# First block of a two-layer graph network: one-hots built four chunks at a time in bf16, places 128 wide, groups of rows handled between the table steps

**Trace summary.** How to read it: one execution, slowest core, us unless ns; L and a number is a source line. 1 busy time by engine, 2 the same in 40 slices (tenths; PEclk the granted TensorE clock), 3 DMA queues, 4 the chain that set the end, 5 groups by cost and what they waited for, 6 DMA issues and landing times. The chain is left out here.

```text
span 3239.2 us, 60605 instructions
## 1 busy us (share of the span) xinstructions
PE 2906.8 (90%) x16427; PEld 2431.8 (75%) x16427; DVE 2557.8 (79%) x6373; ACT 2050.9 (63%) x3083; POOL 2071.3 (64%) x1615
## 2 busy tenths in 40 slices
PE   8223359999999999799999999999879999999999
PEld 2122258888888888688888888888768888888888
DVE  9899968888888888699999999999934444544444
ACT  0256557777776777599999999999833333333333
POOL 0122257777777776588888888888655555555553
PEclk9999999999999999899999999999989999999999
DMA  3399988888888886699999999999789999999996
GB/s 134 150 372 418 416 245 214 213 217 220 214 216 216 216 217 174 217 328 331 330 328 330 330 327 325 331 328 329 271 239 286 288 288 291 286 287 287 287 289 206
DMA packets 304977, 890.18 MB, mean 275 GB/s; under 512 B 67209, under 2 KB 67707, under 8 KB 304922
## 3 DMA queue, kind: packets, MB, share of 16 engines
q1 hardware_dynamic: 189082, 681.53, 60.6%
q0 software_dynamic: 115840, 208.01, 27.0%
HBM read 652.74 MB, written 307.71 MB: 297 GB/s over the span
## 5 line engine op out<-in xcount | busy, mean ns | idle before, releaser
L842 POOL DMA_INDIRECT gathered<-H,idx x826 | 1155.2, 1399 | 515.7 <-issue 245.5
L1230 PE MATMUL out<-Whi,ahi 128*128 128x512 f32 x2832 | 778.6, 397 | 10.0 <-ACT out L925 3.0
L916 ACT ACTIVATE ahi<-agg 128x1024 fp32r<-128x1024 f32 x354 | 360.9, 1019 | 642.6 <-PE agg L1221 642.6
L1230 PE MATMUL out<-Wlo,ahi 128*128 128x512 f32 x2832 | 760.0, 390 | 0.0
L1230 PE MATMUL out<-Whi,alo 128*128 128x512 f32 x2832 | 739.2, 390 | 0.1
L1230 PEld LDWEIGHTS out<-Wlo,ahi 128*128 128x128 f32 x2832 | 532.5, 188 | 115.7
L1230 PEld LDWEIGHTS out<-Whi,alo 128*128 128x128 f32 x2832 | 531.5, 188 | 110.9 <-DVE alo L1041 0.5
L1230 PEld LDWEIGHTS out<-Whi,ahi 128*128 128x128 f32 x2832 | 509.3, 189 | 119.3 <-ACT out L925 26.8
L1033 DVE TENSOR_TENSOR vlo<-gathered,vhi 128x512 fp32r<-128x512 f32 x354 | 242.7, 686 | 317.4 <-ACT vhi L910 317.4
L925 ACT ACTIVATE out<-vec,sqrt_deg 128x512 f32<-128x512 f32 x708 | 457.9, 681 | 14.7 <-PEq L750 8.1
L1041 DVE TENSOR_TENSOR alo<-agg,ahi 128x1024 fp32r<-128x1024 f32 x354 | 428.4, 1210 | 24.6 <-ACT ahi L916 24.4
(11 more groups left out here) (162 smaller groups left out, 3755.0 us busy)
## 6 DMA issues: line engine op xcount, KB each, us to landing
gathered<-H SPq DMA_DIRECT2D x351, 512.0 KB, 6.2
H<-ho SPq DMA_DIRECT2D x250, 512.0 KB, 4.5
x<-in_x_dram SPq DMA_DIRECT2D x165, 512.0 KB, 7.0
X<-x SPq DMA_DIRECT2D x117, 512.0 KB, 8.9
x<-X SPq DMA_DIRECT2D x117, 512.0 KB, 7.5
out_dram<-conv SPq DMA_DIRECT2D x117, 512.0 KB, 9.3
H<-x SPq DMA_DIRECT2D x48, 512.0 KB, 9.6
gathered<-H,idx POOLq DMA_INDIRECT x826, 5.7
```

What stands on the lines that cost most here:

```text
L842: pool.indirect_dma_start(rows, None, H[q][0:end, :], bass.IndirectOffsetOnAxis(ap=idx[p.slot(4)][:, c:c + 1], axis=0), bounds_check=end - ...
L916: nc.scalar.activation(Ahi[p.slot(2)][:, :], Agg[p.slot(2)][:, :], ACT.Copy)\
L1230: m = nc.tensor.matmul(Out[2 * p.slot(2) + j][:, :], a[p.slot(2)][:, c:c + P], w[q][:, f, :], start=False, stop=stop and f == KD - 1, skip ...
```

**Timings so far.**

| | before |
|---|---|
| median of 3 runs | 3242.31 us |
| profiled execution, and its span | 3241.1 us, 3239.2 us |
| PE, DVE, ACT, POOL busy over the span | 2906.8, 2557.8, 2050.9, 2071.3 us |
| DVE busy, 0 to 440 us | 397.28 us |
| DMA share and rate, 30 to 88 us | 0.12, 27 GB/s |
| DMA share, 88 to 100 us | 0.00 |
| DMA share, 130 to 140 us; 170 to 180 us | 1.04; 1.00 |
| granted clock of TensorE, 0 to 440 us | 1.00 |

**Task.**

```python
# x: (30000, 512) f32; src, dst: 30000 int32 edges, sorted by dst
def conv(h, W, b):                      # graph convolution with self-loops
    deg  = segment_sum(1, dst) + 1
    dinv = rsqrt(deg)
    return segment_sum((h @ W)[src] * dinv[src] * dinv[dst], dst) + (h @ W) * dinv**2 + b

h = relu(layernorm(x))
r = h
h = gelu(layer_norm(conv(h, W1, b1), g1, be1))
h = layer_norm(conv(h, W2, b2), g2, be2)
x = x + gelu(h + r)
x = x + conv(relu(layernorm(x)), W3, b3)
```

**Change tried.** The count one-hots of four chunks are made by one `tensor_tensor` each for the low and the high part, in bf16, with the four chunks innermost; TensorE multiplies each of the four, with strides of four elements. A place is split into its low seven bits (one-hot 128 wide, four at a time, three buffers) and its third, which goes into `vals_by`: the edge's four values, kept for the third that the place lies in and zero for the others. All 59 groups but the early 7 were behind the table steps; now `more()` puts a group at 11 points between them, and the places follow behind the other groups, three batches of four behind each. The epsilon step of a group moves behind its places.

```diff
         win_int = sb("win_int", [P, WINDOW], I32)
-        edge_vals = sb("edge_vals", [P, 3, NPAIR, 4], BF16)
+        edge_vals = sb("edge_vals", [P, NPAIR, 3, 4], BF16)
         halves = gathered[:, 10:12, :].rearrange("p k d -> p (k d)").bitcast(BF16)
-        oh_place = [halves[:, u * WINDOW:(u + 1) * WINDOW] for u in range(4)]
-        placeb = halves[:, 4 * WINDOW:5 * WINDOW]
+        oh_place = [halves[:, u * 4 * P:(u + 1) * 4 * P].rearrange("p (j m) -> p j m", m=4) for u in range(3)]
         scratch_f = gathered[:, 4:10, :].rearrange("p k d -> p (k d)")
         scr = [scratch_f[:, k * WINDOW:(k + 1) * WINDOW] for k in range(8)]
-        edge_place = scr[4][:, 0:3 * NPAIR].rearrange("p (c n) -> p c n", c=3)
+        NPL = -(-3 * NPAIR // 4) * 4
+        vals_by = scratch_f[:, 0:18 * NPAIR].bitcast(BF16).rearrange("p (n v) -> p n v", v=12)
+        place_b = scratch_f[:, 18 * NPAIR:18 * NPAIR + NPL // 2].bitcast(BF16)
+        third = scratch_f[:, 20 * NPAIR:23 * NPAIR]
+        place_i, place_lo = (t[:, :, :].rearrange("p h j -> p (h j)")[:, 0:3 * NPAIR] for t in (ints, ints2))
         fl = scratch_f[:, 3 * D:4 * D].rearrange("p (h j) -> p h j", h=2)
-        lo_t = sb("lo_t", [P, NC])
-        hi_t = sb("hi_t", [P, NC])
+        lo_t, hi_t = sb("lo_t", [P, NPAIR]), sb("hi_t", [P, NPAIR])
         sq, deg, spare = (s[:, 0:NTE] for s in scr[4:7])
-        oh_lo = [sb(f"oh_lo{u}", [P, P], BF16) for u in range(4)]
-        oh_hi = [sb(f"oh_hi{u}", [P, NTE], BF16) for u in range(4)]
+        NB = -(-NC // 4)
+        col4 = sb("col4", [P, 2 * P, 4], BF16)
+        lo_b, hi_b = sb("lo_b", [P, 4 * NB], BF16), sb("hi_b", [P, 4 * NB], BF16)
+        hot = scratch_f.bitcast(BF16)
+        oh_lo = [hot[:, u * 4 * P:(u + 1) * 4 * P].rearrange("p (j m) -> p j m", m=4) for u in range(4)]
+        oh_hi = [hot[:, 16 * P + u * 4 * NTE:16 * P + (u + 1) * 4 * NTE].rearrange("p (j m) -> p j m", m=4)
+                 for u in range(4)]
         pair_deg = sb("pair_deg", [P, NPAIR])
...
                 link(nc.vector.tensor_scalar(after[:, :], col[:, 0:P], row[:, 0:1], None, ALU.is_lt))
-                nc.vector.tensor_scalar(placeb[:, :], col_i[:, :], -HALF, None, ALU.add)
+                nc.vector.tensor_copy(col4[:, :, :], col[:, :].unsqueeze(2).broadcast_to([P, 2 * P, 4]))
                 nc.vector.tensor_scalar(row[:, 3:4], row[:, 0:1], -2.0 * P, None, ALU.mult)
...
                 dve.wait_ge(turned, 1)
-                nc.vector.tensor_copy(hi_t[:, :], bank[0][:, 0:NC])
-                link(nc.vector.tensor_copy(lo_t[:, :], bank[1][:, 0:NC]))
+                if NC < 4 * NB:
+                    nc.vector.memset(hi_b[:, NC:4 * NB], -1.0)
+                    nc.vector.memset(lo_b[:, NC:4 * NB], -1.0)
+                nc.vector.tensor_copy(hi_b[:, 0:NC], bank[0][:, 0:NC])
+                link(nc.vector.tensor_copy(lo_b[:, 0:NC], bank[1][:, 0:NC]))
                 def one_hot(t, known):
                     if known is None or known >= TURNS:
                         dve.wait_ge(hot_used, t.n - TURNS + 1)
-                    nc.vector.tensor_scalar(oh_lo[t.u][:, :], colb[:, 0:P], lo_t[:, bass.ds(t.n, 1)], None,
-                                            ALU.is_equal).then_inc(hot_made, 1)
-                    nc.vector.tensor_scalar(oh_hi[t.u][:, :], colb[:, 0:NTE], hi_t[:, bass.ds(t.n, 1)], None,
-                                            ALU.is_equal).then_inc(hot_made, 1)
-                run_pairs(dve, NC, one_hot, 2)
-                dve.wait_ge(hot_used, NC)
+                    for hots, wide, value in ((oh_lo, P, lo_b), (oh_hi, NTE, hi_b)):
+                        nc.vector.tensor_tensor(hots[t.u], value[:, bass.ds(t.n * 4, 4)].unsqueeze(1)
+                                                .broadcast_to([P, wide, 4]), col4[:, 0:wide, :], ALU.is_equal)\
+                            .then_inc(hot_made, 1)
+                run_pairs(dve, NB, one_hot, 2)
+                dve.wait_ge(hot_used, NB)
                 nc.vector.tensor_copy(deg[:, :], bank[2][:, 0:NTE])
...
-                def x_var(g):
+                def x_aggr(g):
                     k = 2 * len(GROUPS[g])
...
                     m.then_inc(xa_done, 1)
+                def x_var(g):
+                    k = 2 * len(GROUPS[g])
                     dve.wait_ge(xa_done, g + 1)
...
-                def x_group(g):
+                def x_group(g, batches=()):
                     if g < len(GROUPS):
...
                     if g < len(GROUPS):
-                        x_var(g)
+                        x_aggr(g)
                     if 2 <= g < len(WK) + 2:
                         low_weights(g - 2)
+                    for b in batches:
+                        place(b)
+                    if g < len(GROUPS):
+                        x_var(g)
...
                     x_group(g)
+                groups = iter(range(EARLY, len(GROUPS)))
+                def more():
+                    g = next(groups, None)
+                    if g is not None:
+                        x_group(g)
...
                 link(nc.vector.tensor_scalar(loc, wd, row[w, 3:4], None, ALU.add))
+                more()
                 nc.vector.tensor_copy(odd, win_int[w, :])
...
                 link(nc.vector.scalar_tensor_tensor(valid, loc, 2.0 * P, valid, ALU.is_lt, ALU.mult))
+                more()
                 link(nc.vector.memset(same[:, 0:1], 0.0))
...
                 link(nc.vector.reduce_sum(said[w, 1:2], same, mybir.AxisListType.X))
+                more()
                 link(nc.vector.reduce_sum(said[w, 0:1], valid, mybir.AxisListType.X))
...
                 nc.vector.tensor_scalar(loc, loc, 0.5, None, ALU.mult)
+                more()
                 link(nc.vector.tensor_tensor(valid, valid, left, ALU.subtract))
...
                     a, b, k = b, (rank1 if b is rank0 else rank0), 2 * k
+                    if k in (8, 64):
+                        more()
                 rank, room = a, b
...
                 nc.vector.tensor_tensor(said[w, 1:2], said[w, 1:2], verdict[w, 0:1], ALU.add).then_inc(said_made, 1)
+                more()
                 dve.wait_ge(summed, 1)
...
                 link(nc.vector.tensor_tensor(loc, loc, rank, ALU.add))
-                link(nc.vector.tensor_scalar(loc, loc, verdict[w, 0:1], -(HALF + 1.0), ALU.mult, ALU.add))
+                link(nc.vector.tensor_scalar(loc, loc, verdict[w, 0:1], -1.0, ALU.mult, ALU.add))
+                more()
                 link(nc.vector.tensor_scalar(win_int[w, :], win_src[w, :], 8, None, ALU.arith_shift_right))
...
+                more()
                 dve.wait_ge(win_turned, 1)
...
                     part = bank[c][:, 0:4 * NPAIR].rearrange("p (v n) -> p v n", v=4)
-                    nc.vector.tensor_copy(edge_place[:, c, :], part[:, 0, :])
-                    for v in range(3):
-                        nc.vector.tensor_copy(edge_vals[:, c, :, v], part[:, v + 1, :])
-                link(nc.vector.memset(edge_vals[:, :, :, 3], 1.0))
-                def place(n):
-                    p, c = n // 3, n % 3
-                    if n >= 4:
-                        dve.wait_ge(place_used, n - 3)
-                    nc.vector.tensor_scalar(oh_place[n % 4][:, :], placeb[:, :], edge_place[:, c, p:p + 1], None,
-                                            ALU.is_equal).then_inc(place_made, 1)
-                late = range(EARLY, len(GROUPS) + 1)
-                each = -(-3 * NPAIR // len(late))
+                    nc.vector.tensor_copy(place_i.rearrange("p (n c) -> p c n", c=3)[:, c, :], part[:, 0, :])
+                    link(nc.vector.tensor_copy(edge_vals[:, :, c, 0:3].rearrange("p n v -> p v n"), part[:, 1:4, :]))
+                more()
+                link(nc.vector.tensor_scalar(place_lo, place_i, P - 1, None, ALU.bitwise_and))
+                nc.vector.memset(edge_vals[:, :, :, 3:4], 1.0)
+                nc.vector.memset(place_b[:, 3 * NPAIR:NPL], -1.0)
+                link(nc.vector.tensor_copy(place_b[:, 0:3 * NPAIR], place_lo))
+                more()
+                link(nc.vector.tensor_scalar(place_lo, place_i, 7, None, ALU.arith_shift_right))
+                link(nc.vector.tensor_copy(third, place_lo))
+                for k in range(3):
+                    m = nc.vector.scalar_tensor_tensor(vals_by[:, :, 4 * k:4 * k + 4],
+                                                       third.unsqueeze(2).broadcast_to([P, 3 * NPAIR, 4]), float(k),
+                                                       edge_vals[:, :, :, :].rearrange("p n c v -> p (n c) v"),
+                                                       ALU.is_equal, ALU.mult)
+                link(m)
+                def place(b):
+                    if b >= 3:
+                        dve.wait_ge(place_used, b - 2)
+                    nc.vector.tensor_tensor(oh_place[b % 3], place_b[:, 4 * b:4 * b + 4].unsqueeze(1)
```

(38 more changed lines are left out.)

**Effect.** Change in run time: -1.7%.

The changed kernel took 3188.07 us (median of 4 runs, 3187.13 to 3189.51), the kernel before 3242.51 us beside it: 54.4 us less, ratio 0.9833 with an interval of 0.9816 to 0.985. The profiled execution took 3187.13 us, its span is 3185.2 us. 3190 us was forecast.

The account below looks back on a forecast made before the run. The first block was taken as bound by transfers, which wait for the degrees from VectorE's count one-hots; 3242 less 35 us for the count and 17 us for the table-step hole gave 3190 us, range 3178 to 3224.

Parts of the forecast that it names:

- 35 us for this: First block, count one-hots: four chunks in two bf16 instructions end the count phase 35 us earlier, so transfers restart earlier.
- 0.92 us for four chunks: Count one-hots on VectorE: 0.35 + 0.57 us for instructions of 512 and 944 columns, against 1.52 us before.
- The assumption on bf16: Count one-hots: bf16 halves the cost of a column, about 1.02 ns in float32.
- way to the other side: Count one-hots: broadcast bf16 at float32 rate, 1.68 us for four; degrees 10 us later, interleaving stalls; 3250 us, slower 0.04.
- VectorE fall behind the transfers: Edge-table steps, 140 to 170 us: 33 us of table steps can't be hidden quite, so 17 of 22 us won.
- 3.3 us of VectorE: Late groups of the first block: 4.9 us each, about 3.3 us without their seven places.
- 5.05 us: Late groups of the first block: transfers of one group, 2.1 MB at 415 GB/s, take 5.05 us.
- cheaper places save nothing: First block, 200 to 380 us: 354 place one-hots of 313 ns lie under transfers; cheaper ones save nothing by themselves.
- a few us, mostly hidden: First block: the wider layout and the extra table steps cost a few us, mostly hidden.
- second term: Edge-table steps, 140 to 170 us: groups set between them feed the queues and win 17 of 22 us unused.
- case in between: TensorE's strided reads hold each of 236 count products at the old pace; only 17 us remain, 3225 us; no chance given.

**Why the prediction was right in its sum, and where a step of it missed.**

The kernel was forecast at 3190 us, 52 us less, and took 3188.07 us, 54.4 us less.

**The main cause: the degrees come earlier, and with them the transfers.** In the kernel before, the transfers of x and H[0] stand still from the time that the ring of 14 buffers is full until the degrees are known (DMA share 0.00 from 88 to 100 us), and VectorE's one-hots for the count set that time. From then on the first block is bound by its transfers: from 200 to 320 us the DMA share was 1.02 before and 1.03 after (414 and 416 GB/s), while VectorE fell from 99% busy to 81%. With the count one-hots made four chunks of edges at a time and nothing else changed, the kernel took 3204.32 us instead of 3240.9: 36.6 us less, most of the 54.4 us of the whole change. In the changed kernel ScalarE's first rows for H[0] came at 75.9 us instead of 111.4. The forecast had 35 us for this, the trace 35.5. It was priced as 0.92 us for four chunks, from float32 rows and the assumption that bf16 halves the cost of a column; it was 0.895 us.

**The assumption on bf16 was the one that could have turned the sign.** Instructions of 512 and 944 columns took 417 and 641 ns. With the table of columns in float32 they took 690 and 1140 ns, and the kernel took 3246.81 us, slower than before. The forecast's way to the other side, 3250 us, was that case, with a stall of the interleaving added. The Trainium skill, on its page "VectorE: DVE Perf Modes", section "What auto-detection actually checks", says that a `tensor_tensor` takes its doubled rate if every tensor is 16-bit with a step of one; by that rule, all three in bf16 would halve the cost of a column and one in float32 would not. This case's traces agree: 224 ns for 432 more columns (641 less 417) in bf16, 450 ns (1140 less 690) with one operand in float32. They show too that the broadcast over the middle dimension, with runs of four elements, does no harm.

**Groups of rows handled between the table steps: right in mechanism, too small.** While VectorE worked out the places of the edges, the kernel before left some 22 us of transfers unused; the forecast took 17 of them as won. With the places left as they were, these groups brought VectorE's last step for the edge tables, the end of the first block's own work, from 391.0 to 371.0 us after the span's start, 20.0 us earlier; with the new places, whose steps are longer, from 398.9 to 374.9 us, 24.0 us earlier. The term was mis-sized because the forecast had VectorE fall behind the transfers there, but with the groups in place, from 90 to 160 us the DMA share was 1.00 or more in every window of 10 us. A group without places was taken at 3.3 us of VectorE, from a stretch in which VectorE also waited for transfers; back to back it takes 3.13 us. And the transfers beside a group were taken at 5.05 us, without the loads of weights that stand in the same queue (six of 256 KB from 100 to 160 us).

**The narrower places: the step that missed.** The forecast said that cheaper places save nothing, as they lie under transfers; that holds: with no group between the table steps VectorE was busy 90.45 us from 200 to 320 us instead of 118.25, and the block ended no earlier. It then called the wider layout and the extra table steps "a few us, mostly hidden", and its sum has nothing for them. The new layout makes the casts of the edge values 1.7 us long instead of 0.94, three times, and adds 4.7 us of value products and about 1.4 us for splitting the place, 8.4 us in all. At that last step they cost 7.9 us with no group between (391.0 to 398.9) and 3.9 us with groups between (371.0 to 374.9): about half was hidden. With everything changed but the places left as they were, the kernel took 3180.43 us, 60.5 us less than the kernel before, where the whole change has 54.4; some 3 us of this lead are a shorter way from there to the first product of the first convolution (21.5 us against 24.6), which no run ties to the places. The added work stands in two stretches of VectorE work without a group, behind which ScalarE had waited 6.02 and 5.71 us, and the DMA share fell to 0.81 and 0.78. Four more groups set into those stretches brought the share back to 1.03 and that step from 374.9 to 367.9 us; the products made twice brought it to 378.7 us. VectorE's idle time farther back is worth nothing to these steps, since it comes later.

**How the sum came out.** At VectorE's last table step: 33.8 us for the count batches and 20.0 us for the groups between, less 3.9 us for the places, 49.9 us together. The forecast's second term of 17 us stood for what was 20.0 - 3.9 = 16.1 us: an underrated gain and a cost left at nothing cancelled, and that the sum came within 2 us of the measured time is in this part luck. The remaining 4.5 us of the measured 54.4 lie on the way to the first product (0.3 us) and within the scatter of the later stages (2780.4 to 2784.5 us in eight profiles).

**TensorE's strided reads did not bind.** The forecast's case in between, 3225 us, was that TensorE's products for the count would keep their old pace of 0.38 us because of their strided reads; four of them fitted into 0.895 us, and VectorE had no idle time in front of its one-hots.

**What to carry to other kernels.**

When transfers bind a stretch, look for what holds them back at its start and for holes in its middle; work that lies under them was worth nothing here, however busy its engine looks (99%). Work set between such transfers is paid for where one piece is so long that the queues run down: 4.7 us added in one piece ended the block 3.8 us later, and four groups of rows set into the two long pieces, which left at most 2.4 us of them unbroken, ended it 7.0 us earlier. Before a change with several parts is taken whole, try each against the rest: here one part took back 3.9 of the 53.8 us that the others had won by the end of the block.

**What had not been expected of the hardware.**

The granted clock of TensorE fell to 0.50 (1.2 GHz) between 64 and 66 us, just behind the last count products of the changed kernel, and stayed there until about 395 us, while the kernel before kept 1.00 (2.4 GHz) over the same stages; the kernel with float32 columns kept 1.00 too. It is not the amount of TensorE's work there: with the count batches alone, the kernel had the place products of before (41.06 us busy from 200 to 320 us, 41.16 us before) and a clock of 0.50. What decides stays open. It cost nothing that can be seen: these products of 4 columns took the same 166 and 187 ns at either level, and from the last table step to the first product 24.6 us passed in the changed kernel and 24.9 us before.

The way from the last table step to ScalarE's first step of the next block took 2.7 us in one of the eight kernels and 5.9 to 6.0 us in the others. The trace puts ScalarE's wait (3.3 and 6.6 us) down to TensorE's sequencer; the cause stays open.

A cast of 354 elements a partition from PSUM to bf16, written 24 bytes apart, took 1.7 us; three casts of 118 written 8 bytes apart took 0.94 us together. A copy of 118 to int32, written 12 bytes apart, took 0.31 us. Whether it is the distance of the writes or their pattern over three dimensions wasn't tried.
